# Routed experts: half of the row scatter, the padding and the block tables moved, ten row buffers, weight copies on VectorE

**Trace summary.** One profiled execution on the slowest core, in us unless ns is written; L12 is line 12 of the kernel. 1 busy time (PEld: TensorE's weight loads), 2 busy tenths in 40 slices (PEclk: granted clock), 3 DMA queues, 4 the chain that ended last, 5 costly groups with the idle time before them and its releaser, 6 DMA issues. The chain is left out here.

```text
span 1368.2 us, 22565 instructions
## 1 busy us (share of the span) xinstructions
PE 1032.3 (75%) x7903; PEld 653.5 (48%) x7903; DVE 771.0 (56%) x2293; ACT 517.0 (38%) x1443; POOL 444.4 (32%) x607
## 2 busy tenths in 40 slices
PE   4886888698777879933886878788876879951884
PEld 2553565367444433431653556356543423341884
DVE  6877843882544691353877853683454692262443
ACT  2643653455311006501752563465211105610452
POOL 4006511650312003355005521650231103442774
PEclk9998999998987888955998999998988798965998
DMA  5001000210001000024000100300001000022123
GB/s 195 2 2 26 22 10 8 86 25 2 18 0 62 1 0 1 7 96 171 1 2 16 33 9 1 93 17 10 11 8 62 1 1 1 2 93 75 51 54 118
DMA packets 25154, 47.59 MB, mean 35 GB/s; under 512 B 6205, under 2 KB 16449, under 8 KB 23632
## 3 DMA queue, kind: packets, MB, share of 16 engines
q1 hardware_dynamic: 22768, 41.89, 9.8%
q0 software_dynamic: 2272, 4.24, 1.0%
HBM read 31.72 MB, written 7.38 MB: 29 GB/s over the span
## 5 line engine op out<-in xcount | busy, mean ns | idle before, releaser
L637 PE MATMUL ps<-place,hT 128*128 128x512 f32 x224 | 125.6, 689 | 26.6 <-DVE normal L1349 24.6
L1632 POOL TENSOR_SCALAR small<-mv 128x4 f32<-128x4 f32 x32 | 7.3, 228 | 339.9 <-DVE mv L1228 339.9
L1679 POOL TENSOR_TENSOR rn<-rn,mhalf 128x8 f32<-128x8 f32 x64 | 112.0, 1750 | 5.3
L1034 ACT ACTIVATE probs<-probs,nm 128x77 f32<-128x77 f32 x256 | 88.5, 347 | 60.1 <-DVE nm L1320 59.7
L628 PE MATMUL ps<-cs,probs 128*77 128x128 f32 (+1 forms) x512 | 81.1, 296 | 30.0 <-ACT probs L1062 19.4
L1516 DVE TENSOR_REDUCE region<-ps 128x2 f32<-128x768 f32 (+3 forms) x88 | 92.0, 1121 | 11.8 <-PE ps L913 11.8
L628 PEld LDWEIGHTS ps<-cs,probs 128*77 128x77 f32 (+1 forms) x512 | 66.3, 157 | 57.6 <-ACT probs L1062 24.5
L1183 ACT ACTIVATE probs<-ps 128x1024 f32<-128x1024 f32 (+3 forms) x44 | 28.4, 706 | 141.3 <-PE ps L936 141.3
L637 PEld LDWEIGHTS ps<-place,hT 128*128 128x128 f32 x224 | 43.2, 216 | 79.9 <-DVE normal L1349 44.7
L1528 DVE COPY region<-ps 64x512 f32<-64x512 f32 x32 | 22.0, 688 | 97.4 <-PE ps L949 96.9
L936 PE MATMUL ps<-region 32*128 32x128 f32 (+3 forms) x512 | 74.6, 521 | 2.8 <-DVE region L1518 2.8
(11 more groups left out here) (266 smaller groups left out, 2445.9 us busy)
## 6 DMA issues: line engine op xcount, KB each, us to landing
region<-region SPq DMA_DIRECT2D x56, 130.0 KB, 2.3
place<-weights SPq DMA_DIRECT2D x4, 1668.0 KB, 11.3
region<-down_in SPq DMA_DIRECT2D x2, 2064.0 KB, 7.7
place<-constants SPq DMA_DIRECT2D x2, 2048.0 KB, 7.7
place<-up_in SPq DMA_DIRECT2D x2, 2048.0 KB, 7.9
region<-rows SPq DMA_DIRECT2D x39, 65.0 KB, 1.8
region<-routed SPq DMA_DIRECT2D x8, 256.0 KB, 5.0
wt<-weights SPq DMA_DIRECT2D x2, 640.0 KB, 6.2
```

The source lines that it names most:

```text
L637: last = nc.tensor.matmul(bank[0:rows, 0:cols], lhsT, rhs, start=(i == 0), stop=(i == len(terms) - 1))
L1034: last = nc.scalar.activation(row, row, ACT.Exp, bias=st.nm[:, i % 2, n:n + 1], accum_out=st.sums_of[:, t % 2, 4 * g + n:4 * g + n + 1])
L1679: g.tensor_tensor(rn, rn, mhalf[:, 0:8], ALU.pow).then_inc(st.norms.sem, 1)
```

**Timings so far.**

| what | us |
|---|---|
| median of 3 runs (lowest, highest) | 1364.48 (1363.26, 1369.08) |
| the profiled execution, its time | 1369.92 |
| the profiled execution, its span | 1368.2 |
| busy: TensorE, VectorE, ScalarE, GpSimd | 1032.3, 771.0, 517.0, 444.4 |
| end of the first round: row scatters begin, wait for them over | 598.22, 620.46 |
| end of the second round: the same | 1219.35, 1241.69 |
| expert block: tables made on VectorE | 1245.32 to 1249.73 |
| expert block: first row load issued, first transpose | 1257.15, 1260.44 |
| expert block: one load of ScalarE's function table, at 1251.44 | 1.28 |
| expert block: the 39 blocks on TensorE | 1260.44 to 1348.56 |

**Reference program.**

```python
x = x + _L0_xattn_ref(_layernorm(x), ctx, ctx, mask, ...)      # A
x = x + _L0_ffn_ref(_layernorm(x), ...)                        # B
x = x + _L1_xattn_ref(_layernorm(x), ctx, ctx, ...)            # C
x = x + _L1_ffn_ref(_layernorm(x), ...)                        # D

def _moe_ffn(nx, gate_W, fc1_w, fc1_b, fc2_w, fc2_b):          # the end of D
    gate_logits = nx @ gate_W
    topk_vals, topk_idx = jax.lax.top_k(gate_logits, 2)
    gate_w = jax.nn.softmax(topk_vals, axis=-1)
    dense_gates = jnp.sum(jax.nn.one_hot(topk_idx, 8) * gate_w[..., None], axis=-2)
    moe_out = jnp.zeros_like(nx)
    for e in range(8):
        h = gelu(einsum('bsd,fd->bsf', nx, fc1_w[e]) + fc1_b[e])
        y = einsum('bsf,df->bsd', h, fc2_w[e]) + fc2_b[e]
        moe_out = moe_out + y * dense_gates[..., e:e + 1]
    return moe_out
```

**Change tried.** Of the second stream's eight row scatters, none is left at the end of its round: they go out in the cross attention of the next round, and after the last round at the start of the expert block. In the first round, before any slot is known, the slots hold a number out of bounds, so that nothing is written. The rows therefore lie elsewhere in their buffer, ahead of which the value buffers are set to zero once. The padding and the tables are made at the end of each round, from the counts so far. Row buffers are ten instead of six. Block numbers are loaded into registers 13 at a time. The copies of the second weights and of the targets go from GpSimd to VectorE, and the scaling of the transposed rows from VectorE to ScalarE. `block_tables` has the instructions that stood in the expert block.

```diff
--- before.py
+++ after.py
@@ -31,8 +31,11 @@
 BLOCKS = (TOKENS * TOP + EXPERTS * (P - 1)) // P
 ROW = P + 2
 DOWN = FFN + FC
-AHEAD = 6
-DOWN_AT = 6144
+AHEAD = 10
+LOADED = 13
+ROWS_AT = 5760
+DOWN_AT = 6944
+TABLES_AT = 7040
 TOPK = 6
 HALF = SEQ // 2
 SCALE = float(HD) ** -0.5
@@ -203,6 +206,7 @@
         self.hidB = part(kz, 3, SEQ)
         self.vnat = part(kz + qz, TILES, VW)
         self.vmix = part(kz + qz + vz, TILES, VW)
+        self.values_rows = part(kz + qz, 2 * vz)
         n = LHEADS * (LHD + 1)
         self.vnat_heads = self.vnat[:, :, 0:n].rearrange("p t (h d) -> p t h d", h=LHEADS)
         self.vmix_heads = self.vmix[:, :, 0:n].rearrange("p t (h d) -> p t h d", h=LHEADS)
@@ -222,8 +226,8 @@
         self.G = sb("G" + s, [P, 4, HEADS])
         self.top = sb("top" + s, [HEADS, 24])
 
-        self.rows = part(0, TOP, TILES, ROW)
-        at = TOP * TILES * ROW
+        self.rows = part(ROWS_AT, TOP, TILES, ROW)
+        at = ROWS_AT + TOP * TILES * ROW
         self.offs = part(at, TILES, EXPERTS)
         self.slot_of = part(at + 32, TILES, EXPERTS)
...
@@ -412,10 +416,9 @@
             def _(dve):
                 v = nc.vector
                 v.memset(mhalf[:], -0.5)
+                v.memset(streams[0].values_rows, 0.0)
                 for st in streams:
-
-                    for values in (st.vnat, st.vmix):
-                        v.memset(values[:, :, LHEADS * (LHD + 1):], 0.0)
+                    v.memset(st.slots[:], SPARE)
                     v.memset(st.probsT[:], 0.0)
                     v.memset(st.small[:], 0.0)
                     v.memset(st.corr[:, SEQ:SEQ + 2], SENTINEL)
+            @block.gpsimd
+            def _(pool):
+                nc.gpsimd.memset(streams[1].values_rows, 0.0)
...
+        def loaded(engine, table, first, n, top):
+
+            registers = [engine.alloc_register(f"{table.name}_{first + i}") for i in range(n)]
+            engine.load(registers, table[0:1, first:first + n])
+            return [engine.snap(r, min_val=0, max_val=top) for r in registers]
+
+        def scatter_rows(st, i, t):
+
+            nc.gpsimd.indirect_dma_start(rows_dram, bass.IndirectOffsetOnAxis(st.slots[:, i, t:t + 1], 0), st.rows[:, i, t, :], None,
+                                         bounds_check=SPARE - 1, oob_is_err=False).then_inc(scattered, 16)
+
+        def block_tables(dve, link):
+
+            v = nc.vector
+            exists, past, used, small, wide = pieces(streams[1].region, TABLES_AT, (EXPERTS, TOKENS // P), (BLOCKS, EXPERTS), (BLOCKS, EXPERTS),
...
+            upto = c("upto").rearrange("p (e n) -> p e n", e=EXPERTS)
+            v.tensor_scalar(numbers[:], taken[:], -1.0, None, ALU.add).then_inc(tables_ready, 1)
+            link(v.tensor_tensor(count, taken[:], c("first_slot"), ALU.subtract))
...
+            v.tensor_scalar(starts[:], start, float(SPARE), None, ALU.min).then_inc(tables_ready, 1)
...
 
-                sp.dma_start(rows_dram[SPARE:SPARE + P, :], nothing[:]).then_inc(padded, 16)
-                sp.wait_ge(pads_ready, 1)
-                for e in range(EXPERTS):
-                    row = nc.sync.value_load(numbers[0:1, e:e + 1], min_val=0, max_val=SPARE - P)
-                    sp.dma_start(rows_dram[bass.ds(row, P), :], nothing[:]).then_inc(padded, 16)
                 sp.dma_start(whole, per_partition(part_dram.rearrange("b n d -> (b n) d"))).then_inc(whole_in, 16)
-                sp.wait_ge(blocks_ready, 2)
-                sp.wait_ge(padded, 16 * (EXPERTS + 1))
+                first_rows = loaded(nc.sync, starts, 0, LOADED, SPARE)
+                sp.wait_ge(scattered, 16 * TOP * TILES)
                 for b in range(BLOCKS):
-                    row = nc.sync.value_load(starts[0:1, b:b + 1], min_val=0, max_val=SPARE)
+                    if b and b % LOADED == 0:
+                        first_rows = loaded(nc.sync, starts, b, LOADED, SPARE)
+                    row = first_rows[b % LOADED]
                     if b >= AHEAD:
                         sp.wait_ge(rows_turned, b - AHEAD + 1)
                         sp.wait_ge(results_ready, b - AHEAD + 1)
@@ -519,7 +560,16 @@
 
             @block.scalar
             def _(act):
-                for b in range(BLOCKS):
+                for i in range(BLOCKS + 2):
+                    if i < BLOCKS:
+                        act.wait_ge(rows_turned, i + 1)
+                        if i >= 2:
+                            act.wait_ge(hidden_made, i - 1)
+                        nc.scalar.activation(xT[:, i % 2, :], turned[i % 2][:, 0:P], ACT.Identity, bias=w("ln2b"), scale=w("ln2w")
+                                             ).then_inc(inputs_ready, 1)
+                    b = i - 2
+                    if b < 0:
+                        continue
                     act.wait_ge(hidden_made, b + 1)
                     act.wait_ge(down_ready, b + 1)
                     if b >= 2:
@@ -540,37 +590,25 @@
                     instruction.then_inc(block_chain, 1)
                     dve.wait_ge(block_chain, chained[0])
 
...
-                v.tensor_scalar(numbers[:], taken[:], -1.0, None, ALU.add).then_inc(pads_ready, 1)
...
-                dve.wait_ge(blocks_ready, 2)
                 for i in range(BLOCKS + 4):
                     if i < BLOCKS:
-                        e = nc.vector.value_load(experts[0:1, i:i + 1], min_val=0, max_val=EXPERTS - 1)
+                        if i % LOADED == 0:
+                            numbers_of = loaded(nc.vector, experts, i, LOADED, EXPERTS - 1)
+                        e = numbers_of[i % LOADED]
                         if i >= 2:
                             dve.wait_ge(hidden_made, i - 1)
                         v.tensor_copy(w1[:, i % 2, :], up[:, bass.ds(e, 1), :].rearrange("p a n -> p (a n)")).then_inc(up_ready, 1)
-                        dve.wait_ge(rows_turned, i + 1)
-                        v.tensor_scalar(xT[:, i % 2, :], turned[i % 2][:, 0:P], w("ln2w"), w("ln2b"), ALU.mult, ALU.add).then_inc(inputs_ready, 1)
+                        if i >= 3:
+                            dve.wait_ge(results_made, i - 2)
+                        v.tensor_copy(w2[:, i % 3, :], down[:, bass.ds(e, 1), :].rearrange("p a n -> p (a n)")).then_inc(down_ready, 1)
+                        dve.wait_ge(rows_in[i % AHEAD], 16 * (i // AHEAD + 1))
+                        if i >= AHEAD:
+                            dve.wait_ge(results_out[(i - AHEAD) % 3], 16 * ((i - AHEAD) // 3 + 1))
+                        v.tensor_copy(targets[:, i % AHEAD:i % AHEAD + 1], rows[:, i % AHEAD, P + 1:ROW]).then_inc(targets_ready, 1)
                     b = i - 4
                     if 0 <= b < BLOCKS:
                         dve.wait_ge(results_made, b + 1)
+                        dve.wait_ge(targets_ready, b + 1)
                         if b >= 3:
                             dve.wait_ge(results_out[b % 3], 16 * (b // 3))
                         v.tensor_scalar(result[:, b % 3, :], made[b % 2][:, 0:P], rows[:, b % AHEAD, P:P + 1], None, ALU.mult
@@ -585,23 +623,13 @@
             @block.gpsimd
             def _(pool):
                 g = nc.gpsimd
-                pool.wait_ge(blocks_ready, 2)
-                for i in range(BLOCKS + 4):
-                    if i < BLOCKS:
-                        e = nc.gpsimd.value_load(experts[0:1, i:i + 1], min_val=0, max_val=EXPERTS - 1)
-                        if i >= 3:
-                            pool.wait_ge(results_made, i - 2)
-                        g.tensor_copy(w2[:, i % 3, :], down[:, bass.ds(e, 1), :].rearrange("p a n -> p (a n)")).then_inc(down_ready, 1)
-                        pool.wait_ge(rows_in[i % AHEAD], 16 * (i // AHEAD + 1))
-                        if i >= AHEAD:
-                            pool.wait_ge(results_out[(i - AHEAD) % 3], 16 * ((i - AHEAD) // 3 + 1))
-                        g.tensor_copy(targets[:, i % AHEAD:i % AHEAD + 1], rows[:, i % AHEAD, P + 1:ROW]).then_inc(targets_ready, 1)
-                    b = i - 4
-                    if 0 <= b < BLOCKS:
-                        pool.wait_ge(results_ready, b + 1)
-                        pool.wait_ge(targets_ready, b + 1)
-                        g.indirect_dma_start(routed_dram, bass.IndirectOffsetOnAxis(targets[:, b % AHEAD:b % AHEAD + 1], 0), result[:, b % 3, :], None,
-                                             bounds_check=TOP * TOKENS - 1, oob_is_err=False).then_inc(results_out[b % 3], 16)
+                for t in range(TILES):
+                    for i in range(TOP):
+                        scatter_rows(streams[1], i, t)
+                for b in range(BLOCKS):
+                    pool.wait_ge(results_ready, b + 1)
+                    g.indirect_dma_start(routed_dram, bass.IndirectOffsetOnAxis(targets[:, b % AHEAD:b % AHEAD + 1], 0), result[:, b % 3, :], None,
+                                         bounds_check=TOP * TOKENS - 1, oob_is_err=False).then_inc(results_out[b % 3], 16)
 
```

(92 more changed lines are left out.)

**Predicted.** The prediction took GpSimd's scatters to bound the rounds' ends and TensorE, with part of VectorE's work, the block loop once row loads left its chain: 1364.5 - 15 - 0.5 - 8 - 1 + 2 = 1342 us, range 1332 to 1353.

**After the run.** Run time went down by 0.56%.

The changed kernel takes 1361.44 us (median of 12 runs, 1356.36 to 1365.94), the kernel before, on the same chip, 1369.06 us (12 runs, 1363.26 to 1373.6). The ratio is 0.9944, 95% interval 0.9923 to 0.9965: 7.6 us faster, where 22 were forecast and 1332 was the low and 1353 the high end of the range. The profiled execution took 1362.34 us, its span is 1360.5 us.

A forecast was written before the change was run, and what follows sets the result against it.

The forecast's parts named there:

- The ends of the rounds: End of each round: with eight scatters left, the round ends near 1234.5 instead of 1241.9, 7.5 us, twice, so 15 us.
- half microsecond forecast for the row loads: Expert block start: row loads wait for eight scatters instead of the pads, near 1257 again; 0 to 1 us, summed as 0.5.
- The row load falls off the chain with ten buffers: Block loop: about 1.9 us of row load exposed every two blocks goes with ten buffers; the loop minus 8 us.
- 2.05 us a block for the changed loop: Block loop: TensorE needs 1.93 us, VectorE about 1.5, partly ahead of TensorE's next need; 2.05 a block instead of 2.26.
- GpSimd trails at the end: End of the expert block: GpSimd, freed of its copies, no longer trails by some scatters; minus 1 us.
- The table of ScalarE as the danger: Block loop: Identity between Gelus swaps tables, two 1.28 us loads a block, 100 us, about 1440; held unlikely, slower 0.03.
- 1 us for the cross attention, 1 for the memsets: Scatters moved into the cross attention, GpSimd nearly idle there, allowed 1 us; larger memsets before the rounds may cost 1.

**Why the forecast of 1342 us was wrong.**

The kernel became 7.6 us faster (1369.06 to 1361.44), not 22. The main cause is the place of one copy in VectorE's queue. The change moved the copy of the second weights from GpSimd to VectorE and put it, with its wait for the end of a second matmul, ahead of the product that the next second matmul waits for. That closes a loop: matmul 1.14 us, copy, targets and product, next matmul, 2.32 us a block, about what a block had taken before with six row buffers (2.26). With the product moved ahead of the copy, and nothing else, the kernel took 1346.67 us and a block 1.90 us. With the copies back on GpSimd it took 1344.16 us. A second, smaller cause is VectorE's loads of 13 registers at a time: with single loads alone the changed kernel took 1356.1 us.

Point by point:

- **The ends of the rounds, forecast 15 us and up to 1 before the row loads: about right.** The trace shows 8.9 us at the first and 8.0 us from the last sum of the second to the first row load. Tables and pads did fit beside the eight scatters that were left. Of the half microsecond forecast for the row loads nothing came: they start 16.0 us after GpSimd's release at the end of the round, against 15.5 before. The six other kernels with the same rounds gained 14.9 to 15.8 us at the two ends in their traces. Alone, with the block loop of before, this half of the change brought less than its rows promise: 9 us by the times (1358.81 against 1367.97), 11 in its trace, where the two ends give 14.9 and 2 go back for the memsets at the start.
- **The row load falls off the chain with ten buffers, forecast 8 us: right in mechanism, and too small.** Ten buffers in the loop of before brought 19 us (1358.81 to 1339.67); the step took TensorE's gap as gone but left 2.05 us a block, and measured was 1.90. In the two traces the gain is 16 us. The row load did stand for 1.9 us on the chain in every two blocks, but little of that was idle time of TensorE: 8.25 of the 65 us from 1284 to 1349. In the changed kernel the row load is off the chain too.
- **2.05 us a block for the changed loop: this step failed.** It read "VectorE [...] about 1.5 us, part of it just ahead of TensorE's next need", and gave that part 0.12 us over TensorE's 1.93. The right question was not how much VectorE does in a block, but what it does between the end of one second matmul and the start of the next. There stand a wait, a copy, the targets and the product, and only the product is needed. Measured is 2.32, that is 0.42 us over the 1.90 of TensorE alone. (The 2.26 us a block before holds, though TensorE's last block ends at 1351.83 and not at 1348.56: from the first second matmul, at 1264.90, to the last, at 1350.67, it is 85.8 us for 38 blocks.) The copy's 0.46 us was in the sum; it had to be laid on the path, since the queue runs in order. The Trainium skill says so on the page "PSUM — Partial Sum Buffer", section "Engine vs sequencer instructions": the queues of ScalarE, VectorE and GpSimd are strictly first in, first out. The trace agrees, as the product waits behind a copy that waits 0.89 us for TensorE.
- **Register loads 13 at a time: not priced.** Each of the two inside the loop takes 3.18 us, 0.24 us a register, and VectorE makes nothing for 3.1 us; the same load ahead of the loop took 1.37 us, 0.11 a register. With single loads, 0.30 us each and hidden in VectorE's waits, the changed kernel took 1356.1 us, 5 less. The two loads delay TensorE by 1.9 us each, and the slower matmuls behind the second, at a granted clock of 0.68, add 1.1. The Trainium skill, page "Runtime: NRT & Kernel Launch", section "Instruction fetch mechanics", gives about 200 ns a register, even in bulk. This trace, with loads from SBUF, has 0.11 and 0.24 us, on either side of it.
- **GpSimd trails at the end, forecast 1 us: wrong.** From the last product to the end it is 16.69 us against 16.33. The last four scatters still follow each other at 1.28 us, since two products were ready almost together just ahead of them.
- **The table of ScalarE as the danger: rightly held unlikely.** In the changed kernel the loop's first Gelu loads a table once (1.28 us, at 1249.19, on the chain of waits), and the Identities between the Gelus load none.
- **1 us for the cross attention, 1 for the memsets.** The memsets cost 2. The cross attention of round 2, in which the moved scatters run, took 96.3 us against 97.2, so the 1 us allowed for them does not show. Round 2 as a whole took 3.8 us longer in the one profiled execution; of six other kernels with the same code there five had 593.0 to 596.4 us and one 600.1, against 596.6 before. In its first layer of local attention, behind the moved scatters, the granted clock was 0.88 against 0.92, and that layer took 113.8 us against 109.3. Why the clock was lower stays open.

What stays open: why the ends of the rounds, worth 15 us in the trace, came to 9 in the times. Those ten runs spread over 16 us. And no run has the product first together with single register loads: by the 5.8 us that the loads cost in the kernel with the product first (1346.67 us), an estimate for it is 1341 us, close to the 1339.67 us of ten row buffers in the loop of before.

**What to carry to other kernels.**

In an in-order queue the place of an instruction counts, with its wait: before work is moved to an engine, write down what that engine does between the event that releases a loop and the instruction that the loop needs, and put the needed one first. When a large edit moves the time little, look for a new limit at the height of the old one: here 2.32 us from the order took the place of 2.26 from the buffers. Of several edits to one loop, try the one that lifts the limit alone: ten row buffers and nothing else in the loop gave 1339.67 us, all the edits together 1361.44.

**What was not expected of the hardware.**

GpSimd, with copies and scatters, was busy for 21.91 of 24 us and yet TensorE ran without a gap: its load had looked like the reason to relieve it. The copy of 128x516 numbers took 0.42 us on VectorE where it stood free, but 0.57 us in the changed loop's steady state; on GpSimd it took 0.62 us. The trace of the changed kernel shows what went with it: all 29 copies of 0.57 or 0.58 us began when a scatter on GpSimd had 0.31 to 0.34 us left to run, and the seven that began with no scatter running took 0.42 or 0.43 us. With the product moved ahead, 37 of 38 copies took 0.42 or 0.43 us, and the one of 0.57 us began with 0.32 us of a scatter left. That the scatter is the cause is not shown by a run of its own. A load of 13 registers in one instruction saved nothing while its engine's queue was on the path: 3.18 us at a stretch against 0.30 us for a single one, though the same load took 1.37 us ahead of the loop.
